# Three PSUM banks in turn for turned rows and slot results, and the slot groups without dense units between them

**Profile.** How to read it: one execution, slowest core, us unless ns; L and a number is a source line. 1 busy time by engine, 2 the same in 40 slices (tenths; PEclk the granted TensorE clock), 3 DMA queues, 4 the chain that set the end, 5 groups by cost and what they waited for, 6 DMA issues and landing times. The chain is left out here.

```text
span 493.5 us, 8349 instructions
## 1 busy us (share of the span) xinstructions
PE 329.0 (67%) x2716; PEld 239.1 (48%) x2716; DVE 273.9 (56%) x688; ACT 251.1 (51%) x417; POOL 202.3 (41%) x226
## 2 busy tenths in 40 slices
PE   0454527967887776887687677867766985446662
PEld 0352314535666555666465556555543773334451
DVE  5588853535526433354455455545733777856785
ACT  5895714255765746564655564654442453333342
POOL 2653586053543545342533342500074474434600
PEclk9999856688989999998988888969997999998997
DMA  8536213264424544362535336552344445456531
GB/s 298 223 87 213 52 40 88 69 200 112 125 72 151 142 137 127 108 187 92 151 84 153 103 70 129 137 88 86 127 147 110 132 117 152 142 154 170 168 108 46
DMA packets 40746, 62.90 MB, mean 127 GB/s; under 512 B 5474, under 2 KB 29186, under 8 KB 40706
## 3 DMA queue, kind: packets, MB, share of 16 engines
q1 hardware_dynamic: 33458, 42.57, 27.3%
q0 software_dynamic: 7248, 19.80, 16.5%
HBM read 46.66 MB, written 15.70 MB: 126 GB/s over the span
## 5 line engine op out<-in xcount | busy, mean ns | idle before, releaser
L563 POOL DMA_INDIRECT xgt<-xtab,ids x91 | 88.9, 977 | 126.5 <-PE tp L854 104.1
L636 ACT ACTIVATE hf<-hf 128x512 f32<-128x512 f32 (+1 forms) x97 | 53.3, 550 | 98.4 <-DVE hf L1259 73.7
L572 POOL DMA_INDIRECT wst<-ytab,slot x60 | 61.0, 1016 | 87.5 <-DVE xs L1283 37.5
L1259 DVE SCALAR_TENSOR_TENSOR hf<-hp,gate_bc 128x512 f32<-128x512 f32 (+1 forms) x64 | 35.6, 556 | 97.5 <-PE hp L889 63.0
L937 PE MATMUL dp<-wt,hhi 128*128 128x256 f16 x204 | 58.4, 286 | 39.0 <-DVE hlo L1266 34.0
L939 PE MATMUL dp<-wt,hlo 128*128 128x256 f16 x204 | 57.7, 283 | 0.0
L940 PE MATMUL dp<-wt,hhi 128*128 128x256 f16 x204 | 57.5, 282 | 0.0
L651 ACT ACTIVATE xgt<-tp 128x1024 f16<-128x1024 f16 (+1 forms) x46 | 46.4, 1010 | 20.8 <-PE tp L854 10.5
L641 ACT ACTIVATE hhi<-hf 128x512 f16<-128x512 f32 (+1 forms) x97 | 53.3, 550 | 7.2 <-issue 0.4
L1276 DVE COPY wst<-yp 128x512 f32<-128x512 f32 (+1 forms) x35 | 23.9, 684 | 56.4 <-PE yp L905 50.3
L1266 DVE SCALAR_TENSOR_TENSOR hlo<-hf,hhi 128x512 f16<-128x512 f32 (+1 forms) x89 | 51.5, 578 | 6.0 <-ACT hhi L641 4.3
(11 more groups left out here) (174 smaller groups left out, 710.8 us busy)
## 6 DMA issues: line engine op xcount, KB each, us to landing
ytab<-wst SPq DMA_DIRECT2D x45, 256.0 KB
wst<-in_wts SPq DMA_DIRECT2D x17, 512.0 KB, 4.5
gate_bc<-gtab SPq DMA_DIRECT2D x32, 256.0 KB
gate_bc<-gtab SPq DMA_DIRECT2D x32, 128.0 KB
xs<-in_x SPq DMA_DIRECT2D x4, 512.0 KB, 4.9
xn<-in_x SPq DMA_DIRECT2D x16, 128.0 KB
out<-xn SPq DMA_DIRECT2D x16, 128.0 KB, 3.0
xtab<-xn SPq DMA_DIRECT2D x3, 512.0 KB, 5.0
```

The lines of the kernel that those rows point to most:

```text
L563: nc.gpsimd.indirect_dma_start(xg[:, a % XRING, :, :].rearrange("p h d -> p (h d)"), None, xtab, bass.IndirectOffsetOnAxis(ids[:, a:a + 1] ...
L572: nc.gpsimd.indirect_dma_start(yk[:, n % KRING, :], None, ytab, bass.IndirectOffsetOnAxis(slot[:, n // K, n % K:n % K + 1], 0))\
L636: nc.scalar.activation(hf[:, k % HP, 0:width(k)], hf[:, k % HP, 0:width(k)], ACT.Square, scale=W_SCALE ** (-0.5 if gated else -1.0))
```

**Timings so far.**

| what | value |
|---|---|
| median of 3 runs | 494.26 us (490.91 to 496.51) |
| the profiled execution | 495.33 us, span 493.5 us |
| TensorE matmul busy | 329.0 us (67%) |
| VectorE busy | 273.9 us (56%) |
| ScalarE busy | 251.1 us (51%) |
| GpSimd busy | 202.3 us (41%) |
| granted TensorE clock, mean | 0.905 |

**Computes.**

```python
xn = layernorm(x)                                  # 2 x 1024 x 256
H = tanh(relu(rope(xn @ W_Q)) + hh_b)              # the branch
s = swap_last_two(group_norm(H)).reshape(xn.shape)
idx, w = route(xn)                                 # 6 of 32 experts a row
for e in range(32):
    acc += gate[:, e] * (square(relu(xn @ W1[e].T)) @ W2[e].T)
shared = square(relu(xn @ Ws1.T)) @ Ws2.T
out = x + s * silu(shared + acc)
```

**Modification.** The banks `tp`, `yp`, `qp` and `sp_` become three banks `rot` and one bank `bp`. Turned rows and slot results take the three banks in the order in which TensorE comes to them, and each use waits for the copy out of the bank three uses before. The branch's products and its turned rows share `bp`, so turning comes after the last of the products. No dense unit stands between slot groups: 23 groups in a row, then 56 dense units (24 wide, 32 narrow). From the start of the adds on, the low half of a dense unit's hidden values (`hlo`) is made by GpSimd between its gathers, no longer by VectorE. Gates of narrow units are loaded two units at a time. The matmuls that place the routed rows are spread over units 4 to 7.

```diff
@@ units
     for g in range(GROUPS):
         out.append(("slots", g, 0))
-        if g * 3 // 5 != (g + 1) * 3 // 5:
-            out.append(dense[n])
-            n += 1
     return out + dense[n:], len(early)
...
-        tp = bank("tp", [P, 2, 2 * KC, P], F16)
         hp = bank("hp", [P, HP, CH])
-        yp = bank("yp", [P, 2, D])
+        rot = bank("rot", [P, 3, 2, D])
         dp = bank("dp", [P, 2, 2, D])
-        qp = bank("qp", [P, 2, D])
-        sp_ = bank("sp_", [P, KC, 2, P])
+        bp = bank("bp", [P, 2, D])
...
-        TURN_AT = lambda p: NORM_AT(p) + 1
-        SM_AT = lambda p: NORM_AT(p) + 2
+        TURN_AT = lambda p: BIAS_AT(PAIRS - 1) + 1 + 2 * p
+        SM_AT = lambda p: TURN_AT(p) + 1
...
+        low_by_dve = lambda k: EARLY <= k < ADD_AT
...
+            elif k < ADD_AT:
+                engine.wait_ge(lo_dve, k - EARLY + 1)
             else:
-                engine.wait_ge(lo_dve, k - EARLY + 1)
+                engine.wait_ge(lo_pool, EARLY + k - ADD_AT + 1)
...
+        uses = []
+        for k in range(NU + 2):
+            if k + 1 in leaves and UNITS[k + 1][0] == "slots" and len(leaves[k + 1]) > 1:
+                uses.append(("turn", k + 1, 1))
+            if k - 2 in leaves and UNITS[k - 2][0] == "slots":
+                uses.append(("leave", k - 2, 0))
+            if k + 2 in leaves and UNITS[k + 2][0] == "slots":
+                uses.append(("turn", k + 2, 0))
+            if k - 2 in leaves and UNITS[k - 2][0] == "slots" and len(leaves[k - 2]) > 1:
+                uses.append(("leave", k - 2, 1))
+        use_no = {use: n for n, use in enumerate(uses)}
+        bank_of = {use: n % 3 for n, use in enumerate(uses)}
+
+        def wait_bank(engine, *use):
+            n = use_no[use]
+            if n < 3:
+                engine.wait_ge(shared_out, len(shared_no))
             else:
-                engine.wait_ge(shared_out, shared_no[exits[n]] + 1)
+                what, k, h = uses[n - 3]
+                if what == "turn":
+                    engine.wait_ge(xt_copied, leaves[k][h][-1] + 1)
+                else:
+                    wait_y(engine, store_no[k, h])
...
+                own = gate_loads[n]
+                kind, c, u = UNITS[own[0]]
+                w = width(own[0])
+                sp.dma_start(gate_bc[:, n % GRING, 0:len(own) * w].rearrange("p (u w) -> p u w", w=w),
+                             gtab[BLOCKS.index(c), u - NS:u - NS + len(own), 0:w].partition_broadcast(P))\
...
-            for n in range(NR * K):
+            def gather_result(n):
...
+            n = 0
+            for k in range(ADD_AT, NU):
+                while n < min(NR * K, adds_by(k - 1) + KRING):
+                    gather_result(n)
+                    n += 1
+                low_h(k)
...
@@ turn_slots
-                if own[0] >= 2:
-                    pe.wait_ge(xt_copied, own[0])
+                wait_bank(pe, "turn", k, h)
@@ second_slots
                 wait_lo(pe, k)
-                wait_exit(pe, n - 1)
+                wait_bank(pe, "leave", k, h)
...
+                if k == 4:
+                    place(range(0, 2))
+                if k == 5:
+                    place(range(2, 5))
                     turn_gates(0)
-                if k == 5:
+                if k == 6:
+                    place(range(5, 8))
                     for b in range(1, len(BLOCKS)):
                         turn_gates(b)
-                    place()
+                if k == 7:
+                    place(range(8, NR))
```

More of the change, by code:

```diff
@@ L211, in build @@
         hlo = sb("hlo", [P, HRING, CH], F16)
-        tp = bank("tp", [P, 2, 2 * KC, P], F16)
         hp = bank("hp", [P, HP, CH])
-        yp = bank("yp", [P, 2, D])
+        rot = bank("rot", [P, 3, 2, D])
         dp = bank("dp", [P, 2, 2, D])
-        qp = bank("qp", [P, 2, D])
-        sp_ = bank("sp_", [P, KC, 2, P])
[L220 to L223, removed]
+        bp = bank("bp", [P, 2, D])
+        flat = lambda b: rot[:, b].rearrange("p a d -> p (a d)")
+        turned = lambda b: flat(b).bitcast(F16).rearrange("p (t h r) -> p t h r", t=2, r=P)
+        flat_q = bp[:, :, :].rearrange("p a d -> p (a d)")
+        flat_g = flat(0)
+        prefix = flat(2)
         x_landed = [sem(f"x_landed{c}") for c in range(NCH)]
@@ L300, in build @@
         dense_no = {k: n for n, k in enumerate(dense_at)}
+        gate_loads, gate_at = [], {}
+        for n, k in enumerate(dense_at):
+            if DENSE[UNITS[k][1]] <= 2 and gate_loads and len(gate_loads[-1]) == 1 and UNITS[gate_loads[-1][0]][1] == UNITS[k][1]:
+                gate_loads[-1].append(k)
+            else:
+                gate_loads.append([k])
+            gate_at[k] = (len(gate_loads) - 1, len(gate_loads[-1]) - 1)
         def width(k):
@@ L331, in build @@
         NORM_AT = lambda p: ROOT_AT(p // HALF) + NEWTON + 1 + p % HALF
-        TURN_AT = lambda p: NORM_AT(p) + 1
-        SM_AT = lambda p: NORM_AT(p) + 2
+        TURN_AT = lambda p: BIAS_AT(PAIRS - 1) + 1 + 2 * p
+        SM_AT = lambda p: TURN_AT(p) + 1
         WK_AT = lambda i: NORM_AT(HALF - 1) + 1 + i
         assert SM_AT(PAIRS - 1) < NU and ROOT_AT(0) + NEWTON <= VAR_AT(HALF)
+        assert all(TURN_AT(p) > NORM_AT(p) for p in range(PAIRS))
         ADD_AT = unit_at[("slots", GROUPS - 1, 0)] + 5
@@ L386, in wait_y @@
                 engine.wait_ge(y_out, v + 1 - y_act_before(v + 1))
-        def wait_exit(engine, n):
-            if exits[n] in store_no:
-                wait_y(engine, store_no[exits[n]])
-            else:
-                engine.wait_ge(shared_out, shared_no[exits[n]] + 1)
+        uses = []
[14 more added lines that the diff above has]
+                engine.wait_ge(shared_out, len(shared_no))
+            else:
+                what, k, h = uses[n - 3]
+                if what == "turn":
+                    engine.wait_ge(xt_copied, leaves[k][h][-1] + 1)
+                else:
+                    wait_y(engine, store_no[k, h])
         @block.sync
@@ L415, in load_gate @@
             def load_gate(n):
-                k = dense_at[n]
                 if n >= GRING:
[L418 to L421, removed]
+                    wait_relu(sp, gate_loads[n - GRING][-1])
+                own = gate_loads[n]
[3 more added lines that the diff above has]
+                             gtab[BLOCKS.index(c), u - NS:u - NS + len(own), 0:w].partition_broadcast(P))\
                   .then_inc(g_landed[n % GRING], 16)
@@ L476, in _ @@
             for k in range(END + 1):
-                if k in dense_no and dense_no[k] + GRING < len(dense_at):
-                    load_gate(dense_no[k] + GRING)
+                if k in gate_at and k == gate_loads[gate_at[k][0]][-1] and gate_at[k][0] + GRING < len(gate_loads):
+                    load_gate(gate_at[k][0] + GRING)
                 if k - 2 in leaves and UNITS[k - 2][0] == "slots":
@@ L574, in _ @@
                   .then_inc(yk_landed[n % KRING], 16)
+            n = 0
[4 more added lines that the diff above has]
+                low_h(k)
+            assert n == NR * K
         @block.scalar
@@ L596, in copy_x @@
                     own = xh[:, :, :, 2 * i * P:(2 * i + 2) * P].rearrange("p h k (t r) -> p t (h k) r", t=2)
-                    nc.scalar.activation(own, (tp if i % 2 == 0 else tq)[:, :, :, :], ACT.Copy).then_inc(xh_ready, 1)
+                    nc.scalar.activation(own, turned(i % 2), ACT.Copy).then_inc(xh_ready, 1)
             def tanh_z(c):
@@ L623, in copy_gates @@
                 nc.scalar.activation(gt[:, 0:n * P].rearrange("e (r j) -> e j r", j=n),
-                                     flat_q[0:E, 0:n * P].rearrange("e (j r) -> e j r", j=n), ACT.Copy)\
+                                     flat_g[0:E, 0:n * P].rearrange("e (j r) -> e j r", j=n), ACT.Copy)\
                   .then_inc(gt_ready, 1)
@@ L650, in copy_slots @@
                 at = own[0] % TRING
-                nc.scalar.activation(xt[:, at:at + len(own), :, :], tp[:, 0:len(own), :, :], ACT.Copy)\
+                nc.scalar.activation(xt[:, at:at + len(own), :, :], turned(bank_of["turn", k, h])[:, 0:len(own), :, :], ACT.Copy)\
                   .then_inc(xt_copied, len(own))
@@ L656, in leave_shared @@
                     act.wait_ge(l2_done, exit_no[k, h] + 1)
-                    nc.scalar.activation(acc[:, own[0]:own[-1] + 1, :], yp[:, 0:len(own), :], ACT.Copy,
+                    nc.scalar.activation(acc[:, own[0]:own[-1] + 1, :], rot[:, 1, 0:len(own), :], ACT.Copy,
                                          scale=1.0 / W_SCALE).then_inc(shared_out, 1)
@@ L664, in leave_slots @@
                     act.wait_ge(y_stored[v % YRING], 16 * (v // YRING))
-                nc.scalar.activation(ysb[:, v % YRING, 0:len(own), :], yp[:, 0:len(own), :], ACT.Copy).then_inc(y_act, 1)
+                nc.scalar.activation(ysb[:, v % YRING, 0:len(own), :], rot[:, bank_of["leave", k, h], 0:len(own), :], ACT.Copy).then_inc(y_act, 1)
             def leave_sum(c):
@@ L711, in _ @@
```

(53 more changed lines are left out.)

**Predicted.** It took TensorE, waiting on single banks, to bound the slot stage, and TensorE's work to exceed GpSimd's behind it. 494 - 35 - 8 + 10 = 461 us; it predicted 462 us, 8 times in 10 between 444 and 487 us.

**Outcome.** Change in run time: -9.0%.

The kernel after takes 449.9 us (median of ten runs; 447.35 to 451.90) against 494.3 us (median of ten; 490.91 to 496.51). The ratio is 0.9097, with a 95% interval of 0.9069 to 0.9125: faster by 9%, or 44 us.

The account below looks back on a forecast made before the run.

Parts of the forecast that it names:

- The largest term: Slot stage: with three banks in turn each use waits for a copy ordered three uses earlier; 35 us counted as gained.
- The smaller terms: Behind the slot stage: 8 us gained from VectorE's relief with paired gate loads, 10 us lost to GpSimd's gathers.
- The 46.6 us of waits: TensorE's waits over single banks, put in the slot stage: 25.5 us for VectorE's and 21.1 us for ScalarE's emptying.
- The 13 dense units that leave the slot stage are only moved.: Slot stage to behind it: their TensorE work is paid there instead; no gain or loss in the sum.
- 8 us gained from VectorE's relief: Narrow units: VectorE loses one low half per unit to GpSimd; with paired gate loads, 8 us counted as gained.
- 10 us lost to 12 gathers ahead of GpSimd's first low half: Behind the slot stage: 12 us of gathers run TensorE and ScalarE dry; part is an existing stall, so 10 us lost.

**Why the prediction came out as it did.**

The prediction was 462 us (444 to 487), faster with a chance of 0.85; measured are 449.9 us. The direction and the main place were right. The largest term, 35 us from three PSUM banks, had the right mechanism and nearly the right size (39.6 us with the dense units left among the groups). Moving the dense units was counted as free and costs 10.0 us. The smaller terms, together counted as 2 us lost, gained 14.8 us. That the time lies in the range is in part luck: some 21 us of gain were missed, and 10 us of loss.

**The main cause.** The slot stage (turning the gathered rows, their two matmuls, storing the results) was slow because TensorE came to one PSUM bank twice in succession and had to wait for the copy between: 43.1 us of waits for a bank in the stage before, 34.8 us of them at such places, and 3.4 us after. Four kernels that all had the rest of the change show what the banks and the order do to it. With one bank each and dense units between the groups: 479.5 us. With only the three banks in turn added: 439.9 us. With only the groups put in a row: 454.8 us. With both, as the change has it: 449.9 us. Three banks in turn alone take 39.6 us off, and that in the slot stage (204.8 us to 166.1 us), where waits for a bank go from 43.5 us to 1.3 us.

**"I count 35 us as gained" from three banks.** With dense units among the groups the banks are worth 39.6 us, near the 35 us; the pair of banks and order is worth 479.5 - 449.9 = 29.6 us. What the prediction did not see is that the new order alone takes the same stall away: with the groups in a row the banks bring only 4.9 us (454.8 us with one bank each). There turnings and results alternate, so most copies run beside other matmuls, and the 25.8 us of bank waits that are left hardly lengthen the stage (140.4 us against 139.2 us). The 46.6 us of waits that the prediction started from are those of the whole run, and the stage starts at 134.3 us, not at 120 us; the stage itself has 43.1 us.

**"The 13 dense units that leave the slot stage are only moved."** This step failed; it put the move at nothing. Their TensorE work is the same, but not their price. Beside slot groups a wide unit lengthens the stage by 2.07 us, behind it the rest by 3.13 us. What sets the higher price behind was not taken apart. A unit there meets the adds and gathers and has no slot group to run beside, and its low half (what the fp16 rounding of its hidden values leaves) is made by GpSimd, which is slower at it. With the three banks and the dense units put back between, the kernel takes 439.9 us. The reordering, added to three banks, costs 10 us of what the banks gain. The Trainium skill ("Perfetto Trace Analysis", section "Optimization Strategy") says that regimes with different most-contended engines may gain by being interleaved; the two runs agree, by 10 us, though the interleaved one also has 13 low halves fewer on GpSimd.

**"8 us gained from VectorE's relief", with paired gate loads.** Two things of opposite sign. Loading the gates of two narrow units at a time is worth 9 us by the medians (13 us by the ratios to the kernel before): with single loads the kernel took 458.8 us. The relief, low halves made by GpSimd instead of VectorE, costs 5 us: with them back on VectorE the kernel took 444.8 us. The list has 97 units, not 93: 60 dense ones stand behind the groups, and GpSimd makes the low halves of 56 of them, 22 wide and 34 narrow. GpSimd takes 1.19 us for a wide low half against 0.68 us, and VectorE gets little for it: 29.1 us of low halves go (22 x 0.682 + 34 x 0.414), but its adds rise from 0.479 to 0.662 us on average and two of the finishing steps from 0.424 to 0.647 and from 0.425 to 0.525 us, 16.2 us in all. These are sums of durations, in which the ends of neighbours overlap; its busy time fell by only 4.8 us.

**10 us lost to 12 gathers ahead of GpSimd's first low half.** This step failed as well. TensorE does run dry there, for 4.6 us, and what ends the gap is that low half. But it idled 4.1 us in the same place before the change, and with no low halves on GpSimd it idles 6.3 us. VectorE stands idle there in all three kernels (8.7, 11.3 and 8.7 us), and by the kernels' order it can only be waiting for the gates of its next unit. So the gap hardly grew, and taking the low halves off GpSimd does not remove it.

**What was missing.** The slot stage starts 10.3 us earlier. Before, ScalarE stood idle for 15.5 us while TensorE placed routed rows and waited for their one-hot masks in one run, and the early units' work came behind. With the placing put back into one run, the first slot matmul starts at 130.3 us instead of 124.0 us, so the spread makes 6.3 us of the 10.3 us; in that kernel ScalarE waits 12.2 us in one piece again. Of the 6.3 us 1.4 to 5 us reach the end. The rest of the 10.3 us was not traced further.

**The sum.** 494.3 us less 14.8 us (paired gate loads and the earlier start, less what the low halves on GpSimd cost; 9 to 16 us by the interval; undone one by one from the kernel after, these three add up to 5 to 14 us, and the new place of the branch's turnings was not tested) less 39.6 us (three banks) plus 10.0 us (order) is 449.9 us. The predicted sum, 494 - 35 - 8 + 10 = 461 us, misses by 11 us: 5 us too little for the banks (35 against 39.6 us), 10 us too little lost for the order, and 17 us too little for the rest (2 us lost against 14.8 us gained).

What stays open: with the groups in a row the stage takes about 6.3 us a group whether there are three banks in turn or one each (139.2 us and 140.4 us in all). TensorE then idles 26 to 30 us, in the first case mostly in gaps for which the profile names no releaser. No run took these apart.

**What to carry to other kernels.**

Write down the order in which the engine that fills PSUM comes to each bank: where two uses of one bank stand back to back, the engine waits for the copy between, and a rotation over several banks (or an order that alternates) takes the wait off. Here one of the two remedies was enough. With the banks in turn, dense work was cheaper among the slot groups, where TensorE has idle time (2.07 us a unit there, 3.13 us behind), so try it there before taking it out. And before work moves to GpSimd, see what VectorE does at that time: here a move that took 29 us of durations from VectorE gave 16 us back and made the kernel 5 us slower.

**What the runs showed of the hardware that was not expected.**

VectorE's adds of two SBUF tensors do not run beside GpSimd's subtraction of two SBUF tensors: they took 471 to 1455 ns with low halves on GpSimd, 472 to 486 ns without. Of 23 adds and finishing steps that began during a low half, 19 ended 0.27 to 0.29 us behind it, and none earlier. VectorE's gated relu, one of whose inputs is in PSUM, kept its 0.69 us (wide) and 0.42 us (narrow) in both kernels, also where it began during a low half. The Trainium skill ("SBUF — State Buffer", section "SBUF: two separate sides") says that GpSimd and VectorE share one pair of ports, which one of them holds for a whole instruction, and that a VectorE operation with two SBUF inputs needs it against a GpSimd operation that reads SBUF; this trace agrees, by an add of 1.44 us that began with a low half and ended 0.28 us behind it.
